# One attention-and-LoRA block: eight 8-bit context places, one coefficient operation, new engine orders

**Profile.** One profiled execution on the slowest core, in us unless ns is written; L12 is line 12 of the kernel. 1 busy time (PEld: TensorE's weight loads), 2 busy tenths in 40 slices (PEclk: granted clock), 3 DMA queues, 4 the chain that ended last, 5 costly groups with the idle time before them and its releaser, 6 DMA issues.

```text
span 182.0 us, 2176 instructions
## 1 busy us (share of the span) xinstructions
PE 161.9 (89%) x790; PEld 116.7 (64%) x790; DVE 112.6 (62%) x223; ACT 73.3 (40%) x92; POOL 57.8 (32%) x48
## 2 busy tenths in 40 slices
PE   0066989987999999999998999999999999999992
PEld 0023434446888777687786844568887788888881
DVE  1798587999989480999374969998840415011011
ACT  3277669493647599999907000203310000000000
POOL 2112020599399864197020001619600000000000
PEclk9999999996999999999999999999999999999999
DMA  4999769999800036446110030000000001410111
GB/s 109 398 413 413 281 199 304 357 271 401 325 0 2 4 115 207 139 139 211 58 58 0 2 112 7 0 0 0 0 4 0 0 0 62 172 58 10 47 58 58
DMA packets 10619, 22.71 MB, mean 125 GB/s; under 512 B 2034, under 2 KB 3058, under 8 KB 10610
## 3 DMA queue, kind: packets, MB, share of 16 engines
q1 hardware_dynamic: 10610, 22.58, 34.8%
HBM read 18.39 MB, written 4.19 MB: 124 GB/s over the span
## 4 chain that ended last, share of the span: by engine, by line
PE 59%; DVE 23%; POOL 9%; issue 3%; DMA 2%; ACT 2%; SPq 0%; DVEq 0%; ACTq 0%; POOLq 0%
PE acc L891 14%; PE acc L893 13%; PE acc L892 13%; POOL w_lo L318 6%; PE acc L856 6%; DVE stats L532 5%; DVE x_sb L589 3%; POOL rstd L313 3%; DVE x_sb L602 3%; DMA x_sb<-x 2%; PE tr L886 2%; PE acc L831 2%; PE t_ps L891 2%; PE t_ps L893 2%; PE t_ps L892 2%
## 5 line engine op out<-in xcount | busy, mean ns | idle before, releaser
L891 PE MATMUL acc<-w_hi,xt_hi 128*128 128x512 f32 x104 | 42.0, 404 | 0.0
L893 PE MATMUL acc<-w_hi,xt_lo 128*128 128x512 f32 x104 | 40.6, 391 | 0.0
L892 PE MATMUL acc<-w_lo,xt_hi 128*128 128x512 f32 x104 | 40.5, 390 | 0.0
L313 POOL TENSOR_TENSOR rstd<-var_eps,neg_half 128x1 f32<-128x1 f32 x16 | 11.0, 689 | 68.5 <-DVE var_eps L536 68.5
L674 DVE SCALAR_TENSOR_TENSOR x_sb<-acc,th,x_sb 128x512 f32<-128x512 f32 x16 | 11.5, 746 | 27.6 <-PE acc L893 27.6
L417 ACT ACTIVATE xt_hi<-tr 128x512 fp32r<-128x512 f32 x16 | 9.0, 595 | 36.4 <-PE tr L886 36.3
L893 PEld LDWEIGHTS acc<-w_hi,xt_lo 128*128 128x128 f32 x104 | 19.5, 188 | 4.3
L891 PEld LDWEIGHTS acc<-w_hi,xt_hi 128*128 128x128 f32 x104 | 19.5, 188 | 4.0 <-issue 0.2
L892 PEld LDWEIGHTS acc<-w_lo,xt_hi 128*128 128x128 f32 x104 | 19.6, 188 | 3.7
L326 POOL TENSOR_TENSOR x_sb<-x_sb,gbias 128x1024 f32<-128x1024 f32 x8 | 19.9, 2504 | 5.0 <-DVE xhat L619 4.9
L532 DVE BATCH_NORM_STATS2 stats<-x_sb 128x6 f32<-128x512 f32 x32 | 20.5, 682 | 1.7 <-DMA x_sb<-x 1.2
(11 more groups left out here) (97 smaller groups left out, 246.9 us busy)
## 6 DMA issues: line engine op xcount, KB each, us to landing
x_sb<-x SPq DMA_DIRECT2D x8, 512.0 KB, 8.6
w_land<-ctx SPq DMA_DIRECT2D x8, 512.0 KB, 9.7
w_land<-w_t SPq DMA_DIRECT2D x8, 512.0 KB, 7.6
raw<-ctx SPq DMA_DIRECT2D x8, 512.0 KB, 4.4
out<-x_sb SPq DMA_DIRECT2D x16, 256.0 KB, 2.1
a_land<-a_t SPq DMA_DIRECT2D x2, 256.0 KB, 9.0
b_land<-b_t SPq DMA_DIRECT2D x2, 256.0 KB, 7.6
gbias<-bias SPq DMA_DIRECT2D x1, 512.0 KB, 6.0
```

The source lines that it names most:

```text
L313: nc.gpsimd.tensor_tensor(rstd[:, i:i + 1], var_eps[:, i:i + 1], neg_half[:, :], ALU.pow).then_inc(rstd_ready, 1)
L891: nc.tensor.matmul(dst, lhs_hi, rhs_hi, start=first, stop=False)
L892: nc.tensor.matmul(dst, lhs_hi, rhs_lo, start=False, stop=False)
L893: return nc.tensor.matmul(dst, lhs_lo, rhs_hi, start=False, stop=last)
```

**Starting point.**

| | before |
|---|---|
| time, median of 3 runs | 184.11 us (184.09 to 184.19) |
| the profiled execution | 184.07 us |
| span of its profile | 182.0 us |
| PE busy | 161.9 us (89%) |
| DVE busy | 112.6 us (62%) |
| ACT busy | 73.3 us (40%) |
| POOL busy | 57.8 us (32%) |
| DMA | 22.71 MB, mean 125 GB/s |

**Computes.**

```python
q = clip(round(v / s + z), 0, 255);  fake_quant(v) = (q - z) * s
x = x + tanh(g_xattn) * (fake_quant(layernorm(x)) @ fake_quant(ctx))
h = layernorm(x)
routing = softmax(mean(h[:, 179:-1]) @ router_W.T + router_b)
base = h @ W.T + b
t = einsum('bsd,erd->bser', h, A)
lora = einsum('bser,eor,be->bso', t, B, routing) * 2
x = x + tanh(g_ffn) * (base + lora)
```

**Change tried.** The 8-bit context of batch 0 gets eight places (early_u8), which lie over memory that raw takes later, so that the context loads of batch 1 wait until batch 0 is centred. The variance is multiplied by the square of the scale ahead of the power, so that rstd is the scale of the quantisation, and one operation makes the bias, which is subtracted. quantise_x of tile 3 and of batch 1 goes from ACT to DVE. The first product is tracked by tile and half (att_done). The base terms run by half of k, the sums for the router (query_part) are apart from xt_low, and the orders of SP, POOL, ACT, DVE and PE are laid out anew. The diff is cut: the renaming of waits, and the rest of the order lists, are left out.

```diff
         x_sb = sb("x_sb", [P, XS, D])
+        with nc.sbuf_tensor("early_u8", [P, K, D], U8) as early_u8:
+            pass
...
-        STATS = [i + first for b in range(B) for first in (b * TB, T + b * TB) for i in range(TB)]
+        STATS = [0, 1, 2, 3, T + 0, T + 1, T + 2, 4, T + 3, 5, 6, 7, T + 4, T + 5, T + 6, T + 7]
+        POWERS = [0, 1, 2, 3, T + 0, T + 1, T + 2, 4, T + 3, 5, 6, 7, T + 4, T + 5, T + 6, T + 7]
...
+        def ctx_8bit(c):
+
+            return early_u8[:, c, :] if c < K else ctx_u8[:, c % 2, :]
...
             def load_ctx(c):
+                if K <= c < K + 4:
+                    wait_centred(sp, K - 1)
...
             load_x(0)
+            load_x(1)
             load_ctx(0)
-            load_x(1)
             load_ctx(1)
+            load_x(2)
             load_ctx(2)
-            load_x(2)
             load_ctx(3)
+            load_ctx(5)
             load_ctx(4)
-            load_ctx(5)
+            load_ctx(6)
             load_x(3)
-            load_ctx(6)
+            load_piece(0)
             load_ctx(7)
-            for i in range(NPIECES):
-                load_piece(i)
-            load_router_and_bias()
-            for c in range(K, K + 4):
-                load_ctx(c)
             load_x(4)
+            load_piece(5)
+            load_piece(2)
+            load_piece(4)
+            load_piece(1)
+            load_piece(10)
+            load_piece(3)
+            load_piece(6)
+            load_ctx(9)
             load_x(5)
+            load_ctx(11)
+            load_piece(8)
+            load_ctx(8)
+            load_piece(11)
+            load_piece(9)
+            load_piece(7)
+            load_bias()
             load_x(6)
-            load_ctx(12)
-            load_ctx(13)
+            load_ctx(10)
+            load_router()
             load_ctx(14)
             load_ctx(15)
+            load_ctx(12)
             store(0, 0)
+            load_ctx(13)
             store(0, 1)
             load_x(7)
...
             rsqrt(3)
+            piece_low(0)
             rsqrt(T + 0)
-            piece_low(0)
             piece_low(1)
+            piece_low(2)
             rsqrt(T + 1)
-            piece_low(2)
             piece_low(3)
-            rsqrt(T + 2)
             piece_low(4)
             piece_low(5)
-            rsqrt(T + 3)
+            rsqrt(T + 2)
             piece_low(6)
             piece_low(7)
+            rsqrt(4)
+            rsqrt(T + 3)
             piece_low(8)
             piece_low(9)
-            piece_low(10)
-            piece_low(11)
-            rsqrt(4)
             rsqrt(5)
             add_bias(0)
+            piece_low(10)
+            add_bias(1)
+            piece_low(11)
             rsqrt(6)
-            add_bias(1)
+            rsqrt(7)
             add_bias(2)
             add_bias(3)
-            rsqrt(7)
-
-
             rsqrt(T + 4)
-            add_bias(4)
             rsqrt(T + 5)
             rsqrt(T + 6)
+            add_bias(4)
             add_bias(5)
+            add_bias(6)
             rsqrt(T + 7)
-            add_bias(6)
             add_bias(7)
...
             def quantise_ctx(c):
                 act.wait_ge(ctx_in[c % K], 16 * (c // K + 1))
-                if c >= 2:
-                    act.wait_ge(ctx_q_ready, c - 1)
-                nc.scalar.activation(ctx_u8[:, c % 2, :], ctx_raw(c), ACT.Identity, bias=par[:, Z2:Z2 + 1],
+                if c >= K + 2:
+                    wait_centred(act, c - 2)
+                nc.scalar.activation(ctx_8bit(c), ctx_raw(c), ACT.Identity, bias=par[:, Z2:Z2 + 1],
                                      scale=inv_s[:, 1:2]).then_inc(ctx_u8_ready, 1)
...
             quantise_ctx(0)
+            quantise_ctx(1)
             centre_x(0)
-            quantise_ctx(1)
             quantise_ctx(2)
+            quantise_ctx(3)
             centre_x(1)
-            quantise_ctx(3)
             quantise_ctx(4)
             centre_x(2)
             quantise_ctx(5)
             quantise_ctx(6)
             quantise_ctx(7)
-            quantise_x(3)
+            piece_high(0)
             centre_x(3)
-            correction(0)
-            piece_high(0)
+            correction(0, 0)
+            correction(0, 1)
             piece_high(1)
             piece_high(2)
-            normalised(0)
+            piece_high(3)
+            piece_high(4)
+            normalised(0, 0)
+            normalised(0, 1)
             xt_high(0, 0)
-            piece_high(3)
+            piece_high(5)
+            piece_high(6)
             xt_high(0, 1)
-            piece_high(4)
-            piece_high(5)
-            normalised(1)
+            quantise_ctx(8)
+            normalised(1, 0)
+            piece_high(7)
             xt_high(1, 0)
+            piece_high(8)
+            quantise_ctx(9)
+            normalised(1, 1)
+            centre_ctx(8)
             xt_high(1, 1)
-            piece_high(6)
-            piece_high(7)
-            normalised(2)
+            scaled_bias()
+            normalised(2, 0)
+            piece_high(9)
+            normalised(2, 1)
+            centre_ctx(9)
             xt_high(2, 0)
...
+                if scaled:
+                    nc.vector.tensor_scalar(var_eps[:, i:i + 1], mv[:, i, 1:2], LN_EPS, s1_sq[:, :],
+                                            ALU.add, ALU.mult).then_inc(var_ready, 1)
+                else:
+                    nc.vector.tensor_scalar(var_eps[:, i:i + 1], mv[:, i, 1:2], LN_EPS, None,
+                                            ALU.add).then_inc(var_ready, 1)
 
             def ln1_stats(t):
                 dve.wait_ge(x_in[t], 16)
-                statistics(t, t)
+                statistics(t, t, True)
 
             def ln1_coef(t):
 
-                dve.wait_ge(rstd_ready, nth[t] + 1)
-                nc.vector.tensor_scalar(q_scale[:, t:t + 1], rstd[:, t:t + 1], inv_s[:, 0:1], None, ALU.mult)
-                nc.vector.tensor_scalar(q_mean[:, t:t + 1], rstd[:, t:t + 1], mv[:, t, 0:1], neg_inv[:, :],
-                                        ALU.mult, ALU.mult).then_inc(coef_step, 1)
-                dve.wait_ge(coef_step, t + 1)
-                nc.vector.tensor_scalar(q_bias[:, t:t + 1], q_mean[:, t:t + 1], par[:, Z1:Z1 + 1], None,
-                                        ALU.add).then_inc(coef_ready, 1)
+
+                dve.wait_ge(rstd_ready, powered[t] + 1)
+                if t not in X_BY_ACT:
+                    nc.vector.scalar_tensor_tensor(out=q_bias[:, t:t + 1], in0=mv[:, t, 0:1],
+                                                   scalar=rstd[:, t:t + 1], in1=par[:, Z1:Z1 + 1], op0=ALU.mult,
+                                                   op1=ALU.subtract).then_inc(coef_ready, 1)
+                else:
...
+            def query_part(t, h):
+                dve.wait_ge(xt_hi_ready, 2 * t + h + 1)
+                lo, hi = q_cols[t % TB]
+                half = tr[h][:, :].rearrange("p (k r) -> p k r", r=P)
+                nc.vector.reduce_sum(q_part[:, q_tiles.index(t % TB), h * HB:(h + 1) * HB], half[:, :, lo:hi],
+                                     AX_X).then_inc(q_parts, 1)
+
             def xt_low(t, h):
-
                 j = t % TB
                 dve.wait_ge(xt_hi_ready, 2 * t + h + 1)
                 half = tr[h][:, :].rearrange("p (k r) -> p k r", r=P)
-                if j in q_tiles:
-                    lo, hi = q_cols[j]
-                    nc.vector.reduce_sum(q_part[:, q_tiles.index(j), h * HB:(h + 1) * HB], half[:, :, lo:hi], AX_X)
                 nc.vector.tensor_tensor(xt_lo[:, j, h * HB:(h + 1) * HB, :], half,
                                         xt_hi[:, j, h * HB:(h + 1) * HB, :].bitcast(F32),
                                         ALU.subtract).then_inc(xt_lo_ready, 1)
 
             def query(b):
...
+            ln1_stats(0)
+            ln1_stats(1)
             ln1_coef(0)
             quantise_x(0)
+            ln1_coef(1)
             centre_ctx(0)
-            ln1_stats(1)
+            ln1_stats(2)
             centre_ctx(1)
-            ln1_coef(1)
             quantise_x(1)
             transposed_xq(0)
             centre_ctx(2)
-            ln1_stats(2)
+            ln1_coef(2)
             centre_ctx(3)
-            ln1_coef(2)
+            quantise_x(2)
             transposed_xq(1)
-            quantise_x(2)
             centre_ctx(4)
+            ln1_stats(3)
             centre_ctx(5)
-            ln1_stats(3)
             centre_ctx(6)
             ln1_coef(3)
+            quantise_x(3)
+            centre_ctx(7)
             transposed_xq(2)
-            centre_ctx(7)
-
-
-            attention_out(0)
+            row_constant(0)
+            attention_out(0, 0)
+            attention_out(0, 1)
             transposed_xq(3)
             correct_x(0)
             ln2_stats(0)
-            attention_out(1)
+            attention_out(1, 0)
+            attention_out(1, 1)
             ln2_coef(0)
+            row_constant(1)
             correct_x(1)
```

(266 more changed lines are left out.)

256 lines of the change are left out of this document (147 added, 109 removed).

**Effect.** Faster: a run takes 3.3% less time than it did.

| | before | after |
|---|---|---|
| median | 184.15 us (184.09 to 184.46, 4 runs) | 178.16 us (177.80 to 178.54, 4 runs) |
| ratio | | 0.9672, 95% interval 0.9648 to 0.9695 |
| span of the profile | 182.0 us | 175.7 us |
| PE, DVE, ACT, POOL busy | 161.9, 112.6, 73.3, 57.8 us | 158.2, 118.2, 67.6, 59.9 us |

The account below looks back on a forecast made before the run. PE was taken to bound the kernel from about 66 us, so earlier gains are all kept: 2.5 + 1.2 + 0.8 = 4.5 us, from 184.15 us to likeliest 179.6 us, range 176.3 to 183.2.

Parts of the forecast that it names:

- PE sets the end from 66 us: From about 66 us PE is busy 33.07 of 34.00 us to 100 us, so only earlier losses can be won.
- The front wins 2.5 us: Between 10 and 28 us, where DVE is the limit, the last context tile is centred about 2.5 us sooner.
- the price of 1.6 us for the coefficients: On DVE in the front, one coefficient operation instead of three saves 0.4 us a tile, 1.6 us for four.
- The start, which was to stay: 10.1 of PE's 13.5 us of waits for context tiles from 10 to 28 us, taken to remain.
- 1.2 us of the idle: From 36 to 46 us, half-tile waits, mixed base terms and earlier low parts win 1.2 of PE's 1.76 us idle.
- 0.8 us of the clock: From 36 to 46 us, granted clock 0.83 costs an estimated 1.7 us, of which 0.8 us comes back.
- Batch 1 changes little: Batch 1 puts four quantisations on DVE, but PE waits for nothing long there; the tail stays.
- The other side: PE waits for piece 7 near 42 us and DVE in batch 1, loses 4.5 and 1.5 us: 185.6 us; slower 0.09.

**Why the prediction was right, and where its steps were not.**

The measured 178.16 us lies inside the 176.3 to 183.2 us that were given, 1.4 us under the 179.6 us named as likeliest. The direction and the place of the gain were right; the reasons for half of the sum were not.

**The main cause.** The new early orders of the engines, as one set, made most of the gain. Of the 6.0 us they are 5.1, the eight places and the shorter coefficients under the old orders are 1.5, and the new late orders take 0.65 back. Early is what comes before PE has done the base terms of tiles 0 and 1, late is the rest. Four kernels show it, all with the eight places and the shorter coefficients. With all orders old the kernel took 182.64 us. With the early orders of all engines new it took 177.51 us. With PE's early list alone put back in that one it took 184.65 us, 7.1 us more. With PE's early order new and the orders of the other engines old it took 188.83 us, 11.3 us more (9.8 in its fastest execution, the one with the granted clock at 1.00 throughout). So neither part is of use without the other, and both end above 182.64 us. The 7.1 us are due to PE's list, since nothing else differs there. The 5.1 us are those of the set: the kernel with all orders old also lacks the finer pieces (halves of a tile with waits of their own) and quantises tile 3 on ACT, and what these give under the old orders was not run. PE's new order interleaves half tiles of the first product, transposes and half terms of the second, so there is mostly something whose inputs are ready; the new orders of loads, ACT, POOL and DVE bring inputs in that sequence. The traces show the effect in PE's waits: before 66 us and behind the start, PE waited 2.4 us for xt_lo (the low part of a transposed half, made by DVE) and 0.7 us for a low weight with the old orders and for neither with the new ones, where 0.8 us for a normalised half and 1.0 us that the profile puts down to no other engine came instead; the lost time until 61 us fell from 23.3 to 17.9 us. Which of the other four engines' orders matters most stays open.

**PE sets the end from 66 us, so what is won before is kept: right.** PE's lead over the kernel before was 5.4 us at 61 us and 6.0 us at the end.

**The front wins 2.5 us because each tile's coefficients shrink from three operations to one, because the places let ACT run ahead, and because the statistics of tile 1 fill a wait: size right, cause wrong.** PE's lead at 28 us was 2.8 us. But with the three operations back the changed kernel took 178.03 us, and with two places back 178.01 us, against 178.16 us, so neither by itself carries any of it there; both put back together were not run. The step that failed is the price of 1.6 us for the coefficients: DVE was the busiest engine from 9 to 18 us before (8.07 of 9.00 us, and 8.44 after), but its busy share is no bound on PE once PE has other work at hand. On the old orders the two together were worth 1.5 us (184.11 to 182.64 us). The size came out by pieces that the forecast did not have. The start, which was to stay, moved from 10.1 to 11.7 us, since PE's list now begins with transposes of x that ACT gets ready behind two context tiles; behind the start PE lost 2.6 us until 28 us instead of 7.0. DVE began to centre the last context tile of batch 0 at 22.1 us instead of 26.8, 4.7 us sooner where 2.5 had been expected, and at 25.5 us with the places and the coefficients on the old orders, so most of this is the order's. That the sum of this stretch fitted was luck.

**Between 36 and 46 us 1.2 us of the idle and 0.8 us of the clock come back: the first mis-sized, the second wrong.** The half clock cost nothing at the end of the kernel before. Two profiles of the kernel before, one with 3.4 us at the lower level of 1.2 GHz and one without, had spans of 182.0 and 182.1 us, since the one without it waited 0.9 us longer for xt_lo and 0.3 us longer for a low weight, and by 61 us PE had lost 23.3 us in both. Against the profile with it, the lead is 4.7 us at 46 us, and 1.5 us of that were no gain. Against the profile without it, the lead in this stretch grew only from 2.8 to 3.2 us. Afterwards, however, where the prediction expected nothing, it grew by 2.2 us: between 46 and 61 us the kernel before loses 1.1 us more at a wait for xt_lo (just after 48 us) and about 0.8 us at one for a low weight (at 59 us), worked out from the gaps between PE's instructions in the profile without the half clock. The forecast read one wait out of the profile and took the chain behind it to be free. The 1.5 us by which it fell short are the sum of these misses: 0.3 us more by 28 us, 1.6 us less from there to 46 us, 2.2 us more from 46 to 61 us and 0.6 us more behind it.

**Batch 1 changes little: right, with two opposite pieces.** The lead rose by 1.7 us from 61 to 118 us and fell by 1.3 us in the next six. With the late orders back, and the quantisations of batch 1 on ACT, the kernel took 177.51 us against 178.16 us, so on balance the new late orders bring nothing.

**The other side, waits for weight piece 7 near 42 us, 6.0 us worse: right in kind, far too dear.** PE has a gap of 1.0 us after 38.85 us and one of 1.2 us after 41.24 us, and in both ACT had just waited for a load. These are ACT's rows on the timeline (start us, us, instruction, the idle time before it and what ended it):

```profile
38.06 1.24 ACT L444 ACTIVATE ctx_u<-raw,par,inv_s 128x1024 uint8<-128x1024 f32 x1 [1.79 <-DMA raw<-ctx]
...
40.97 1.06 ACT L458 ACTIVATE w_hi<-w_land 128x1024 fp32r<-128x1024 f32 x1 [0.97 <-DMA w_land<-w_t]
```

Behind the first ACT made the normalised half that PE wanted, behind the second the high part of a transposed half. The two gaps are 2.2 us together, and the early lead bears them; the order of the loads was not put back alone, so what it costs in all is not shown.

**What to carry to other kernels.**

Where several in-order engines feed one, try a new order of the consumer only with producers laid out for it: here both together took 177.51 us, the consumer's old order on the new producers 184.65 us, and its new order on the old producers 188.83 us, where all old took 182.64 us. A saved operation on the busiest engine, or a lost stretch of clock, is worth what the next wait of the bounding engine leaves of it, so look for that next wait before adding it to a sum: 3.4 us at the lower clock changed nothing in the kernel before, while in the kernel with only PE's order new the executions at lower mean clocks were the longer ones. And when one change bundles several, put each back alone: here each of the two named first cost nothing to take out, and both were worth 1.5 us on the old orders.

**What the hardware showed that was not expected.**

DVE's operation with two inputs in SBUF runs long when POOL works. In the kernel after, the correction of x (L651) takes 1.28 us alone and 3.50 us at 38.76 us, while POOL makes low weights. A small operation can run long too: the single coefficient operation of the change, 128x1, takes 0.22 us at 9.81 us, and 2.35 us at 83.12 us, where POOL began an operation of some 2.4 us at 83.05 us.

```profile
83.12 2.35 DVE L603 SCALAR_TENSOR_TENSOR q_bias<-mv,rstd,par 128x1 f32<-128x1 f32 x1 [0.66 <-POOL rstd L364]
```

Even an operation with one tensor input does so, late in the kernel after; DVE and POOL on the timeline (start us, us), one fence for each engine:

```profile
118.57 2.82 DVE L679 TENSOR_SCALAR xhat<-x_sb,mv,rstd 128x1024 f32<-128x1024 f32 x1
121.31 0.68 DVE L693 TENSOR_TENSOR xt_lo<-tr,xt_hi 128x512 fp32r<-128x512 f32 x1
```

```profile
118.45 5.17 POOL L382 TENSOR_TENSOR x_sb<-x_sb,gbias 128x1024 f32<-128x1024 f32 x2
```

The same normalisation with the old late orders, where POOL has only a power of 128x1 beside it (from 118.35 us on):

```profile
118.58 0.81 DVE L683 TENSOR_SCALAR xhat<-x_sb,mv,rstd 128x1024 f32<-128x1024 f32 x1
```

POOL's first operation of the two ended at 120.84 us, 2.27 us after DVE's had begun; with the 0.80 us of the normalisation that makes 3.07 us, not far from the 2.82 us. PE's gap of 0.8 us after 122.45 us follows on it, in the stretch where the lead fell; the contention itself was not isolated by a run. The Trainium skill, "SBUF — State Buffer", section "Who interferes with whom", says that DVE in a 2-port mode, or with two SBUF inputs against a GpSimd operation that reads SBUF, shares one port pair with GpSimd, and, of the 2-port mode, that whoever issues first holds it for its whole instruction. If the normalisation runs in such a mode, which no run here shows, it must wait in full, and the trace agrees (2.82 us against 0.80 us). The rule leaves out operations with at most one SBUF input outside these modes, and xt_lo, which reads PSUM and SBUF, kept its 0.68 us at 121.31 us while POOL was busy.

The other one is the clock. The same kernel ran once with 3.4 us at 1.2 GHz from about 42 us on, behind an idle stretch of 1.5 us, and once without, behind the same 1.5 us. The Trainium skill, "TensorE: Matmul & The Clock Gate", section "What's actually happening", says that the number of matmuls that one kernel runs at the lower level differs from run to run; the two profiles agree (most of 15 instructions from 42 to 46 us, and none of 25), and the span stayed the same (182.0 and 182.1 us).
